# Attention with a conditioned layer norm, 64 heads: a third bank for the row maxima, tiles turned at other steps, and the exponentials in two buffers

**Profile.** One profiled execution on the slowest core, in us unless ns is written; L12 is line 12 of the kernel. 1 busy time (PEld: TensorE's weight loads), 2 busy tenths in 40 slices (PEclk: granted clock), 3 DMA queues, 4 the chain that ended last, 5 costly groups with the idle time before them and its releaser, 6 DMA issues.

```text
span 1444.0 us, 35369 instructions
## 1 busy us (share of the span) xinstructions
PE 1341.3 (93%) x10948; PEld 925.3 (64%) x10948; DVE 915.8 (63%) x1634; ACT 703.3 (49%) x1374; POOL 984.0 (68%) x755
## 2 busy tenths in 40 slices
PE   6998999999999999999999999999998989897993
PEld 4897666667675767667676767667555555554562
DVE  5346767666666767676666767666666666665635
ACT  4221555555555545555455545545554545463441
POOL 2443275656565778878787878877796969696645
PEclk9899999999999999999999999999999999998997
DMA  7577534333334544445354544436352525253221
GB/s 236 161 204 208 133 100 118 99 112 94 94 109 115 154 115 131 96 139 150 111 148 109 153 110 132 118 106 151 104 151 64 128 66 126 69 124 81 73 65 62
DMA packets 216698, 174.00 MB, mean 121 GB/s; under 512 B 105493, under 2 KB 186517, under 8 KB 216633
## 3 DMA queue, kind: packets, MB, share of 16 engines
q1 hardware_dynamic: 214456, 166.83, 43.1%
q0 software_dynamic: 1984, 6.29, 1.2%
q10 hardware_dynamic: 192, 0.07, 0.0%
HBM read 113.29 MB, written 58.51 MB: 119 GB/s over the span
## 4 chain that ended last, share of the span: by engine, by line
PE 68%; POOL 13%; issue 8%; DVE 5%; POOLq 2%; ACT 1%; DMA 1%; SPq 1%; ACTq 0%; DVEq 0%
PE ps_a L804 12%; PE ps_o L835 12%; PE ps_st L818 11%; PE ps_w L767 9%; PE ps_w L709 8%; POOL p L1597 8%; PE ps_s L848 6%; DVE half_max L1318 4%; PE ps_st L767 3%; POOLq L1457 1%; PE ps_w L882 1%; ACT p L1094 1%; PE ps_w L755 1%; PE ps_a L798 1%; PE ps_s L860 1%
## 5 line engine op out<-in xcount | busy, mean ns | idle before, releaser
L1318 DVE TENSOR_REDUCE half_max<-ps_a 128x1 f32<-128x512 f32 x944 | 625.9, 687 | 368.8 <-PE ps_a L804 366.4
L1094 ACT ACTIVATE p<-ps_st 128x512 f32<-128x512 f32 x1024 | 575.0, 601 | 507.8 <-PE ps_st L818 480.0
L1597 POOL TENSOR_TENSOR p<-p 128x1024 f32<-128x1024 f32 x240 | 568.7, 2389 | 291.4 <-PE ps_o L835 291.0
L818 PE MATMUL ps_st<-q_stack,k_stack 98*128 98x512 f32 x1024 | 411.9, 404 | 22.5 <-ACT p L1094 20.5
L804 PE MATMUL ps_a<-k_stack,q_stack 96*128 96x512 f32 x944 | 396.9, 422 | 8.2 <-DVE half_max L1318 5.7
L835 PE MATMUL ps_o<-p,v_head 128*32 128x256 f32 x4096 | 252.2, 386 | 0.0
L804 PEld LDWEIGHTS ps_a<-k_stack,q_stack 96*128 96x128 f32 x944 | 177.8, 189 | 105.7 <-issue 44.4
L818 PEld LDWEIGHTS ps_st<-q_stack,k_stack 98*128 98x128 f32 x1024 | 195.0, 191 | 72.7 <-ACT p L1094 46.1
L835 PEld LDWEIGHTS ps_o<-p,v_head 128*32 128x32 f32 x4096 | 129.7, 111 | 97.5 <-issue 14.0
L767 PEld LDWEIGHTS ps_w<-hT_s,wqkv_s 128*128 128x128 f32 x1056 | 153.5, 189 | 17.0
L767 PE MATMUL ps_w<-hT_s,wqkv_s 128*128 128x256 f32 x1056 | 157.8, 281 | 0.0
(11 more groups left out here) (184 smaller groups left out, 1147.9 us busy)
## 6 DMA issues: line engine op xcount, KB each, us to landing
qk_scratch<-qkT_s SPq DMA_DIRECT2D x108, 256.0 KB, 2.4
q_stack<-qk_scratch SPq DMA_DIRECT2D x192, 128.0 KB, 2.6
k_stack<-qk_scratch SPq DMA_DIRECT2D x192, 128.0 KB, 2.8
x_tile<-in_x SPq DMA_DIRECT2D x34, 256.0 KB, 4.9
gq_s<-gain_bias_scratch SPq DMA_DIRECT2D x16, 512.0 KB, 4.3
v_scratch<-v_parts SPq DMA_DIRECT2D x32, 256.0 KB, 3.3
v_head<-v_scratch SPq DMA_DIRECT2D x64, 128.0 KB, 2.1
att_scratch<-o_stage SPq DMA_DIRECT2D x240, 32.0 KB, 1.5
```

The costliest lines, as they stand in the source:

```text
L818: pe.matmul(ps_st[:, ST_BANK[2 * k + e], :], k_stack[0:98, s, k * 128:(k + 1) * 128], q_stack[0:98, s, e * 512:(e + 1) * 512], start=True, ...
L1094: nc.scalar.activation(p32[:, k, e * 512:(e + 1) * 512], ps_st[:, ST_BANK[2 * k + e], :], ACT.Exp).then_inc(exp_done, 1)
L1318: V.tensor_reduce(half_max[:, s % 2, item:item + 1], A_BANK[bank], AX.X, ALU.max).then_inc(a_used, 1)
L1597: G.tensor_tensor(p32[:, slot, :], p32[:, slot - 2, :], p32[:, slot, :], ALU.add).then_inc(pair_added, 1)
```

**Starting point.**

- profiled execution, its span: 1445.65 us, 1444.0 us
- busy in the span: TensorE, VectorE, ScalarE, GpSimd: 93%, 63%, 49%, 68%
- TensorE busy from 440 to 920 us (iterations with tiles and output): 462.2 of 480 us, granted clock 1.00
- TensorE busy from 1010 to 1390 us (mostly bare iterations): 347.4 of 380 us, granted clock 0.97
- one score matmul, one exponential, one maximum: 404 ns, 601 ns, 687 ns
- one pair sum of GpSimd: 2389 ns

**Reference program.**

```python
def _sln(h, w, ln_g, ln_b, Wg, bg, Wb, bb):          # layer norm with a gain and a bias made from w
    ln = (h - mu) / jnp.sqrt(var + EPS) * ln_g + ln_b
    return (w @ Wg.T + bg)[:, None, :] * ln + (w @ Wb.T + bb)[:, None, :]

# x: 4 x 1024 x 512 float32, 16 heads of 32
h = _sln(hidden, w, ln_g, ln_b, Wg, bg, Wb, bb)
qkv = (h @ Wqkv.T + bqkv).reshape(B, N, num_heads, hd, 3)
energy = jnp.einsum('bhqd,bhkd->bhqk', q, k)
att = jax.nn.softmax(energy, axis=-1) / D ** 0.5
out = jnp.einsum('bhqk,bhkd->bhqd', att, v)
h1 = out @ Wp.T + bp + hidden
return _sln(h1, w, ln_g, ln_b, Wg, bg, Wb, bb) + h1
```

**Modification.** In iterations 0 to 10 the maxima get `ps_st[:, 2]` as a third bank, and the turned scores keep two. The two input tiles of an iteration are turned at steps 24 and 28 of the iteration before, ahead of the bursts of these steps, and no longer at the ends of step 0; the projections of fills 2 and 7 and the residual and norm work on GpSimd move to other steps. From iteration 11 on, the order of the banks for the maxima changes (the first use of `ps_w` comes two items later, and the last before the output sums moves too), and the exponentials of odd heads go to a second buffer, `p_far`, which takes the room of the input weights. In iteration 15 some late output work moves by a few steps.

```diff
-PROJECTED = {(0, "start"): [(0, 0, 0, 6)], (0, "end"): [(1, 0, 0, 6)],
-             (2, "end"): [(2, 0, 0, 6)], (3, "mid"): [(2, 1, 0, 3)], (3, "end"): [(2, 1, 3, 6)]}
-for _fill in range(3, 9):
+PROJECTED = {}
+for _fill in range(2, 7):
...
+for _fill in (7, 8):
+    PROJECTED[4 * _fill - 7, "end"] = [(_fill, 0, 0, 4)]
+    PROJECTED[4 * _fill - 6, "mid"] = [(_fill, 0, 4, 6), (_fill, 1, 0, 2)]
+    PROJECTED[4 * _fill - 6, "end"] = [(_fill, 1, 2, 6)]
...
-EVACUATED = {0: 0, 1: 1, 2: 4, 3: 8, 4: 12, 5: 16, 6: 20, 7: 24, 8: 28, 9: 31}
+EVACUATED = {2: 4, 3: 8, 4: 12, 5: 16, 6: 20, 7: 23, 8: 27, 9: 31}
+NEXT_TURNED = {24: 0, 28: 1}
...
-RESIDUAL_STEP = {12: 0, 24: 1}
+RESIDUAL_STEP = {12: 0, 27: 1}
...
-NORM_GAIN_STEP = {16: 0, 28: 1}
-OUT_NORM_STEP = {19: 0, 24: 1}
+NORM_GAIN_STEP = {16: 0, 24: 1}
+OUT_NORM_STEP = {19: 0, 20: 1}
...
-V_STORE_STEP = {22: 0, 26: 1}
+V_STORE_STEP = {22: 0, 25: 1}
...
-        wqkv_s = sb("wqkv_s", [128, 2, 3, DC, 512], FR)
...
+        with nc.sbuf_tensor("wqkv_s", [128, 2, 3, DC, 512], FR) as wqkv_s:
+            pass
+        p_far = sb("p_far", [128, SLOTS, 1024])
...
-        ACC_ADD_STEP = {9: (0, 1), 10: (2, 3), 18: (4,), 20: (5,), 22: (6,), 24: (7,)}
-        LATE_MM_STEP = {8: 0, 10: 1}
-        LATE_SUM_STEP = {9: 0, 11: 1}
-        LATE_HIGH_STEP = {4: 0, 5: 1}
+        ACC_ADD_STEP = {9: (0, 1), 10: (2, 3), 20: (4,), 22: (5,), 24: (6,), 26: (7,)}
+        LATE_MM_STEP = {10: 0, 12: 1}
+        LATE_SUM_STEP = {11: 0, 13: 1}
+        LATE_HIGH_STEP = {5: 0, 6: 1}
...
+        ST_BANK_WIDE = [0, 1] * 8
+        ST_AFTER_WIDE = [r - 2 for r in range(16)]
...
-                bank = BARE_BANK[n] if mode == "bare" else (A_LEAD + n) % 2
+                bank = BARE_BANK[n] if mode == "bare" else WIDE_BANK[n] if mode == "tiles" else (A_LEAD + n) % 2
...
-                user = users.get(bank, LAST_USER[bank])
+                user = users.get(bank, WIDE_USER if bank == 3 else LAST_USER[bank])
...
-        BARE_BANK = [2, 1, 0] * 18 + [2, 1, 0, 1, 0, 2, 0, 1, 2, 0, 1, 0, 1, 0]
-        FILL_FREED = {0: -1, 59: 1}
+        BARE_BANK = [1, 0] + [2, 1, 0] * 17 + [1, 0] * 4 + [2] + [1, 0] * 3
+        WIDE_BANK = [3, 1, 0] * 7 + [1, 0] + [3, 1, 0] * 15
+        WIDE_USER = 65 - 68
+        FILL_FREED = {2: -1, 61: 1}
         LAST_USER = {0: -1, 1: -2, 2: -6}
-        BARE_USED = {0: 54, 1: 62}
+        BARE_USED = {0: 50, 1: 61}
...
+        def p_of(v, near):
+            return p32 if near or v % 2 == 0 else p_far
...
-        A_BANK = [ps_a[:, 0, :], ps_a[:, 1, :], ps_w[:]]
+        A_BANK = [ps_a[:, 0, :], ps_a[:, 1, :], ps_w[:], ps_st[:, 2, :]]
...
-                need(pe, exp_done, 64 * g + 16 * s + ST_AFTER[2 * k + e] + 1)
-                pe.matmul(ps_st[:, ST_BANK[2 * k + e], :], k_stack[0:98, s, k * 128:(k + 1) * 128],
+                need(pe, exp_done, 64 * g + 16 * s + (ST_AFTER_WIDE if wide else ST_AFTER)[2 * k + e] + 1)
+                pe.matmul(ps_st[:, (ST_BANK_WIDE if wide else ST_BANK)[2 * k + e], :], k_stack[0:98, s, k * 128:(k + 1) * 128],
...
-                    mm = pe.matmul(ps_o[HD * e:HD * e + HD, 0:QW], v_head[:, s, k, :], p32[:, k, e * QW:(e + 1) * QW],
+                    mm = pe.matmul(ps_o[HD * e:HD * e + HD, 0:QW], v_head[:, s, k, :], p_of(s, near)[:, k, e * QW:(e + 1) * QW],
...
                 turned_scores(0, 0, 0, e)
-            def iteration(i, mode, outs, first=False):
+            pe.wait_ge(tile_ev, 8 * (LEAD - 1) + 3 + PAIR_BEFORE)
+            def iteration(i, mode, outs, first=False, more=False, joining=False):
...
-                                        pe.wait_ge(tile_ev, 8 * (i + LEAD + 1) + PAIR_BEFORE)
+                                        pe.wait_ge(tile_ev, 8 * (i + LEAD + 1) + (1 if more else 0) + PAIR_BEFORE)
+                                    elif (fill, part, lo) == (9, 0, 0) and more:
+                                        pe.wait_ge(tile_ev, 8 * (i + LEAD + 1) + 2 + PAIR_BEFORE)
                                     out_part(pair, fill - 8, part, lo=lo, hi=hi)
-                        project("start")
+                        if first and step == 0:
+                            stage(LEAD, 0, 0)
                         for use in uses[:1]:
                             a_item(*use)
                         after = (i, s, k + 1) if k < 7 else (i + (s + 1) // 4, (s + 1) % 4, 0)
...
                             after = None
+                        if joining and step == 0:
+                            pe.wait_ge(a_used, A_LEAD + 68 * i + WIDE_USER + 1)
                         if after:
-                            turned_scores(*after, 0)
+                            turned_scores(*after, 0, wide=tiles)
...
                         for use in uses[1:2]:
                             a_item(*use)
                         if after:
-                            turned_scores(*after, 1)
+                            turned_scores(*after, 1, wide=tiles)
                         for use in uses[2:]:
                             a_item(*use)
+                        if more and step in NEXT_TURNED:
+                            a = NEXT_TURNED[step]
+                            if a == 1 and outs:
+                                pe.wait_ge(out_summed, 2 * pair + 1 + ONE)
+                            stage(i + LEAD + 1, a, 0)
...
+                        near = tiles or (joining and s == 0)
...
                         project("end")
-            iteration(0, "tiles", False, first=True)
+                        if first and step == 0:
+                            stage(LEAD, 1, 0)
+            iteration(0, "tiles", False, first=True, more=True)
...
-                iteration(i, "tiles", False)
-            with pe.Fori(FIRST_OUTS, LAST_TILES) as i:
-                iteration(i, "tiles", True)
-            with pe.Fori(LAST_TILES, LAST) as i:
+                iteration(i, "tiles", False, more=True)
+            with pe.Fori(FIRST_OUTS, LAST_TILES - 1) as i:
+                iteration(i, "tiles", True, more=True)
+            iteration(LAST_TILES - 1, "tiles", True)
+            iteration(LAST_TILES, "bare", True, joining=True)
+            with pe.Fori(LAST_TILES + 1, LAST) as i:
...
-            def exps(i, step, paired):
+            def exps(i, step, paired, tiles, behind):
...
-                freed = 16 * i + 4 * (step // 8) + j - 3
+                freed = 16 * i + 4 * (step // 8) + j + 1 - 4 * behind
...
-                    nc.scalar.activation(p32[:, k, e * 512:(e + 1) * 512], ps_st[:, ST_BANK[2 * k + e], :], ACT.Exp
+                    nc.scalar.activation(p_of(step // 8, tiles)[:, k, e * 512:(e + 1) * 512], ps_st[:, (ST_BANK_WIDE if tiles else ST_BANK)[2 * k + e], :], ACT.Exp
...
-                    if fill in (0, 1):
-                        tile_high(i + LEAD, fill)
-                    paired = not last or s == 0
-                    exps(i, step, paired)
+                    if first and step < 2:
+                        tile_high(LEAD, step)
+                    paired = not last or s < 2
+                    if joining and step == 8:
+                        act.wait_ge(tile_mm, 8 * PAIRS)
+                    exps(i, step, paired, tiles, 1 if tiles or (joining and s == 0) else 2)
+                    if more and step - 1 in NEXT_TURNED:
+                        tile_high(i + LEAD + 1, NEXT_TURNED[step - 1])
...
-                    if k == (6 if paired else 2) and not (first and s == 0):
+                    if k == (6 if not last or s == 0 else 2) and not (first and s == 0):
...
                     if fill in (2, 3, 4, 5):
...
                         ring(uses[:1])
-                        if tiles and fill in (0, 1):
-                            take(i + LEAD, fill)
+                        if first and step < 2:
+                            take(LEAD, step)
                         ring(uses[1:])
+                        if norms and step in NEXT_TURNED:
+                            take(i + LEAD + 1, NEXT_TURNED[step])
...
-                    if step == 2:
-                        out_finish(LATE - 1, 0, 10 * (LATE - 1) + ONE)
-                        finish_late(LATE - 1, 0)
                     if step == 3:
...
-                    if step == 5:
+                    if step == 4:
+                        out_finish(LATE - 1, 0, 10 * (LATE - 1) + ONE)
+                    if step == 6:
...
+                        finish_late(LATE - 1, 0)
                     if step == 7:
...
-                G.tensor_tensor(p32[:, slot, :], p32[:, slot - 2, :], p32[:, slot, :], ALU.add).then_inc(pair_added, 1)
+                p = p_of(s, near)
+                G.tensor_tensor(p[:, slot, :], p[:, slot - 2, :], p[:, slot, :], ALU.add).then_inc(pair_added, 1)
```

More of the change, by code:

```diff
@@ L805, in a_item, with turned_scores @@
                           k_stack[0:96, s, half * 512:(half + 1) * 512], start=True, stop=True).then_inc(a_ready, 1)
-            def turned_scores(g, s, k, e):
+            def turned_scores(g, s, k, e, wide=True):
```

(48 more changed lines are left out.)

**Effect.** New time over old: 0.9631, so faster.

The changed kernel takes 1394.41 us (median of four runs, 1391.54 to 1398.13), against 1447.3 us before: ratio 0.9631, 95% interval 0.9597 to 0.9666, so 3.7% faster. The prediction said 1412 us with a range from 1398 us. The profiled execution took 1395.35 us, its span 1393.7 us.

A forecast was written before the change was run, and what follows sets the result against it. TensorE was taken to bound iterations 0 to 10. Gains of 28, 10 and 4 us sum to 42 us; less some 8 us for moved waits, 34 us come off 1446.6, giving 1412 us, range 1398 to 1432.

The forecast's parts named there:

- TensorE is the bound, and only its waits can go: Iterations 0 to 10: TensorE bounds them; the diff takes no matmul away, so only its waits can go.
- Iterations 0 to 10 gain 28 us: 27 us in seven iterations with output work, perhaps 6 us in four without, 5 us off for two score banks: 28 us.
- the early turning: Iterations with output work: tiles turned ahead of long bursts are evacuated beneath them, removing waits of about 3 us per iteration.
- the third bank: Iterations 0 to 10: the maxima's turning waits for an older item, saving about 0.2 us, or 0.8 us in four heads.
- The new bank order of iterations 11 to 14: Two items more of slack remove about two thirds of TensorE's 10.8 us and 4.5 us waits around output sums: 10 us.
- The second buffer for the exponentials: Iterations 11 to 14: ScalarE's 22.4 us of waiting for GpSimd vanish, but VectorE's maxima then limit; counted as 4 us.
- The last iteration: Iteration 15: the prediction gave no term for it.
- Waits that move elsewhere: Whole kernel, no place named: waits moved elsewhere keep some 8 us of the 42 us gained.

**Why the prediction was wrong.**

The change gained 52 us, 1447 to 1394 us, where 34 were forecast. The main cause is that TensorE, which bounds the kernel, waits less, in three places; with some of the waits stretches at the lower clock went too: putting back the work on iterations 0 to 10 costs 28 us (1422.6), putting back the bank order of iterations 11 to 14 costs 20 us (1414.7), and putting back the order of the last iteration 10 us (1404.8). The three add up to 59 us, 6 more than the change gained; in the spans of the profiled executions they add up to 53 (24, 18 and 11), against 50 gained.

- **TensorE is the bound, and only its waits can go.** Right: the matmuls are the same 10948, and the gain is idle time, plus slower matmuls at the lower clock.
- **Iterations 0 to 10 gain 28 us.** The size was right, 26.6 us by the trace, its make-up was not. Iterations 4 to 9, with output, gained 2.9 us each and not 3.8 (iteration 10 only 1.3), iterations 1 to 3, without, gained 2.8 us and not 1.5. And the two parts were priced as independent, 3 us for the early turning and 0.8 us for the third bank. With the early turning alone an iteration with output takes 81.2 us (0.9 us less than before), with the third bank alone 81.7 us at best and 83.5 us in the mean, with both 79.2. For the whole kernel: 1422.6 us with neither, 1419.3 us with the early turning alone (single runs from 1412.8 to 1424.3, so no clear gain), 1425.2 us with the third bank alone, 1394.4 us with both. The third bank takes one from the scores, and the copy of a turned tile outside a burst then holds TensorE for 0.94 us instead of 0.48. The early turning gives VectorE more to do around the bursts, and with two banks TensorE waits for it, 0.94 us ahead of one burst and in many weight loads of the maxima's scores. Each part removes what makes the other expensive. The two banks for the scores also cost something in the first head, which the forecast did not place: the scores behind its turned tiles wait 0.75 us for ScalarE, where they waited 0.48 us, the granted clock is 0.66 from 145 to 160 us, where it was 1.00, and the head takes 18.5 us and not 14.8. All five kernels run here with two banks for the scores show it (clock 0.66 or 0.67), and none of the three with three banks.
- **The new bank order of iterations 11 to 14 removes two thirds of 15 us, 10 us.** This was the first step that failed, a term mis-sized by half: putting the old order back costs 20 us. The waits for the output sums and before the output products went almost wholly, 10.8 and 4.5 us in the trace. The idle time also understates a wait: behind 0.48 us of idle time a score starts 0.88 us after the one before it, where 0.24 us is usual, and the granted clock falls behind some waits. In the kernel before, TensorE waits 1.55 us at 1230.3 us, and the stretch behind it shows a clock of 0.66:

```profile
1230.30 0.50 PE L804 MATMUL ps_w<-k_stack,q_stack 96*128 96x512 f32 x1 [1.55 <-DVE h_t L1254]
...
1232.17 2.89 PE L835 MATMUL ps_o<-p,v_head 128*32 128x256 f32 x32
```

```profile
1225.00:1230.00 5.00, 3.75 (x17) 2.68 (x15) 3.38 (x6) 2.39 (x4) 1.50 (x1) 1.00 0.17 48
1230.00:1235.00 5.00, 4.70 (x41) 2.44 (x45) 3.06 (x7) 1.19 (x2) 0.00 (x0) 0.66 0.00 1
```

  That burst of 32 matmuls takes 2.89 us there and 1.91 us at the full clock.
- **The second buffer for the exponentials gives 4 us.** Too much: with one buffer the kernel takes 1394.6 us, no more than the 1394.4 us with two. ScalarE then waits 21 us for GpSimd, but TensorE only 2 us for ScalarE; the trace gives the buffer 0.6 us in each of iterations 12 to 14.
- **The last iteration was left out.** This was the second step that failed, a term put at nothing. It is worth 10 us by the times and 6.7 us by the trace. The wait list of the kernel before had the sign of it, a single 7.4 us of TensorE waiting for ScalarE's exponentials. ScalarE had stopped for 10 us at the copy of the output operand, which GpSimd had not yet normalised. With that work back at its old steps the wait is 7.35 us again; the changed kernel's longest wait of TensorE from there to the end is 2.2 us. The rows of the kernel before show it:

```profile
1329.36 2.48 POOL L1483 TENSOR_TENSOR att_t<-att_t,scale_t 128x512 f32<-128x512 f32 x2
1330.65 0.63 ACT L1060 ACTIVATE oT_s<-att_t 128x512 fp32r<-128x512 f32 x1 [9.97 <-POOL att_t L1483]
...
1331.82 0.80 PE L818 MATMUL ps_st<-q_stack,k_stack 98*128 98x512 f32 x1 [7.40 <-ACT p L1094]
```

- **Waits that move elsewhere keep 8 us.** This allowance rested on no row, and it was too large, the third step that failed. From 440 to 920 us TensorE is busy 476.9 of 480 us now, where it was 462.2, and nothing has moved there. Something has in iteration 12: a score waits for the load of its row of maxima, 2.59 us, and the clock falls behind it. The changed kernel and the six with a part put back all have this wait, from 1.6 to 2.6 us; the kernel before had 1.2 us of it in iteration 11.

```profile
1113.08 0.79 PE L834 MATMUL ps_st<-q_stack,k_stack 98*128 98x512 f32 x1 [2.59 <-DMA q_stack<-max_rows]
```

```profile
1105.00:1110.00 5.00, 5.00 (x57) 2.96 (x57) 3.16 (x7) 2.45 (x7) 5.00 (x4) 1.00 0.67 177
...
1113.00:1117.00 4.00, 3.92 (x15) 2.55 (x19) 2.08 (x3) 2.33 (x4) 3.29 (x3) 0.50 0.19 40
1117.00:1120.00 3.00, 3.00 (x38) 1.39 (x32) 0.00 (x0) 0.06 (x1) 0.01 (x1) 0.56 0.78 216
```

  That head takes 23.3 us where its like takes 18.2 in the next iteration, 5.1 us lost; in iteration 11 0.7 us are lost so, and before the change 2.3 us were. So about 3.5 us moved there, not 8. The row is ready at 1106.6 us and the DMA queue issues its load at 1110.36, behind eight other transfers that it issues from 1106.34 us on; whether that place in the queue is the cause was not tried.

By the trace the sum comes out so: 26.6 us up to iteration 11 (28 forecast), 17.0 us in iterations 11 to 14, or 20.5 without the wait that moved there (14 forecast with the buffer), 3.5 us taken off for that wait (8 forecast) and 6.7 us in the last stretch (none forecast), 50.3 us in all. That the first term came out nearly right is partly luck, as the parts that it was added up from did not.

**What to carry to other kernels.**

When one engine is near its bound, list each of its waits by place and count them all, a single long one in the last iteration too; what stands in the list of another engine (21 us of ScalarE waiting for GpSimd) counts only where the bound engine then waits for that engine. Two changes that pass a bank from one user to another and move the work that needs it are to be priced together: here one alone took some 3 us off the kernel, no more than its runs differ among themselves, the other alone added 3 us, and together they took off 28 us. Short waits of TensorE cost more than their idle time once the clock falls behind them, and an allowance for waits that may appear elsewhere should name the row that would hold it.

**What the runs showed of the hardware.**

The granted clock fell to its lower level, 1.2 GHz of 2.4, behind waits of 1.5 to 2.6 us: after 1.55 us at 1230 us before the change (0.66 in the next five us; there TensorE had also waited 0.90 us at 1223 us) and after 2.59 us at 1113 us after it (0.50, then 0.56; TensorE was busy all of the time from 1105 to 1110 us). In the kernel with three banks for the maxima and late turning it fell after 1.47 and 0.94 us (0.66), yet at 787 us of the same kernel, behind the same two waits, it stayed at 1.00. The Trainium skill, "TensorE: Matmul & The Clock Gate", Part 1, says that the clock has two levels only, set by how busy the engine has lately been, and that the moment of a change varies with how the activity falls against the chip's own timing; the trace agrees, as the score matmuls start 0.24 us apart at 1.00 and 0.43 us apart at 0.50, and equal waits do not always have the same price. So iterations of one loop came out at 81.7 us with a granted clock of 1.00 and at 83.1 to 84.8 us with 0.96 to 0.98, in the kernel with three banks for the maxima and late turning, and in the one with two banks and early turning at 81.1 to 81.3 us with one of 83.0 (clock 0.98).
